# A tall matrix product with row sums: bf16 products on three-part weights against float32r products on two-part weights

## The edit

Every product is now made in float32r, a 4-byte type. W becomes two parts, a float32r copy and the float32r rest, with two columns of ones in front, so the moving operand has 258 columns instead of 385. TensorE no longer reads x out of the DMA's ring: VectorE copies it, two tiles at a time, into a ring of four float32r tiles (`x_ring`), and after the copy and the check the DMA slot is free. VectorE makes both parts of W as well. ScalarE alone checks the low halves of the ring's x. For the last tiles (five instead of six) ScalarE converts x bank by bank (`x_last`) ahead of the products, and VectorE does six of the eight checks of those banks, two of them after the last output is computed. The ring has 24 tiles in pieces of six, and then pieces of 5, 4, 3, 2, 2, 1, 1, 1, 1. The head tile with its own buffers is gone.

```diff
+F32R = mybir.dt.float32r
...
-LOW, TOP = 0, 1
-PARTS = 3
...
-UNIT = 3
-SLOTS = 6
-RING = SLOTS * UNIT
-ROUNDS = 5
-UNITS = ROUNDS * SLOTS
-LOOP = UNITS * UNIT
-PIECES = (3, 3, 4, 4, 4,
-          4, 4, 4, 3, 3,
-          4, 4, 4, 3, 3,
-          3, 3, 3, 3, 2, 2, 2,
-          2, 2, 2, 2, 2, 1, 1, 1, 1, 1, 1, 1, 1)
-LAST = 6
+LOW = 0
+SUM = 2
+UNIT = 2
+SLOTS = 2
+DEEP = SLOTS * UNIT
+RING = 24
+PIECE = 6
+MAIN = 3 * RING
+TAIL = (5, 4, 3, 2, 2, 1, 1, 1, 1)
+PIECES = (PIECE,) * (MAIN // PIECE) + TAIL
+LOOP = MAIN + sum(TAIL)
+UNITS = LOOP // UNIT
+W_LAST_BEHIND = MAIN // PIECE - 1
+LAST = 5
 FINAL = tuple((b, 0, LAST) for b in range(7)) + ((7, 0, 4), (7, 4, LAST))
-CHECKED = ((0, 2), (2, 4), (4, 6), (6, 7), (7, 8), (8, 9))
+CHECKED = tuple((b, b + 1) for b in range(7)) + ((7, 9),)
 PAIRS = ((0, 2), (2, 4), (4, 6), (6, 7), (7, 8))
-POOL_PAIRS = 2
-ALONE = LAST - UNIT
+POOL_PAIRS = 3
+DVE_CHECKS = 6
...
         xw = sb("xw", [P, RING, ROW], F32)
-        xw_head = sb("xw_head", [P, B + (1 + UNIT) * L], F32)
-        xw_short = sb("xw_short", [P, ROW], F32)
-        w_alone = sb("w_alone", [P, ALONE * L], F32)
+        xw_short = sb("xw_short", [P, 1, ROW], F32)
+        w_last = sb("w_last", [P, LAST, L], F32)
         x_final = sb("x_final", [P, BANKS, LAST, P], F32)
-        w_rest = sb("w_rest", [P, 4, UNIT * L], F32)
-        parts_head = sb("parts_head", [P, 1, N], BF16)
-        parts_short = sb("parts_short", [P, 1, N], BF16)
-        parts = sb("parts", [P, SLOTS, UNIT, N], BF16)
-        parts_alone = sb("parts_alone", [P, ALONE, N], BF16)
-        low_max = sb("low_max", [P, 2 * CHECKS], F32)
-        dve_out = sb("dve_out", [P, 2, UNIT * DVE_WORDS // 2], BF16)
-        act_out = sb("act_out", [P, 2, 2 * LAST * P], BF16)
+        x_ring = sb("x_ring", [P, DEEP, B], F32R)
+        parts = sb("parts", [P, DEEP, N], F32R)
+        x_last = sb("x_last", [P, BANKS, LAST, P], F32R)
+        parts_last = sb("parts_last", [P, LAST, N], F32R)
+        low_max = sb("low_max", [P, CHECKS], F32)
+        dve_out = sb("dve_out", [P, 2, LAST * P // 2], BF16)
+        act_out = sb("act_out", [P, 2, UNIT * B], BF16)
...
         @block.gpsimd
         def _(pool):
-            nc.gpsimd.memset(parts_head[:, :, ONES:N], 1.0)
-            nc.gpsimd.memset(parts_short[:, :, ONES:N], 1.0)
-            nc.gpsimd.memset(parts[:, :, :, ONES:N], 1.0)
-            nc.gpsimd.memset(parts_alone[:, :, ONES:N], 1.0)
+            nc.gpsimd.memset(parts[:, :, 0:SUM].bitcast(F32), 1.0)
+            nc.gpsimd.memset(parts_last[:, :, 0:SUM].bitcast(F32), 1.0)
             nc.gpsimd.memset(one[:, :], 1.0)
             nc.gpsimd.memset(low_max[:, :], 0.0).then_inc(ones_set, 1)
             for k, n in enumerate(PIECES):
                 pool.wait_ge(piece_in[k], 16)
-                for j in range(n):
-                    pool.sem_inc(slot_in[FIRST_TILE[k] % RING + j], 1)
+                pool.sem_inc(tiles_in, n)
...
         @block.sync
         def _(sp):
-            sp.dma_start(xw_short[0:short, :], edge(1)).then_inc(short_in, 16)
-            sp.dma_start(xw_head[:, :], edge(0)).then_inc(head_in, 16)
+            sp.dma_start(xw_short[0:short, 0, :], edge(0)).then_inc(short_in, 16)
             for k, n in enumerate(PIECES):
-                last_unit = (FIRST_TILE[k] + n - 1) // UNIT
-                if last_unit >= SLOTS:
-                    sp.wait_ge(products_done, used(last_unit - SLOTS))
-                    sp.wait_ge(dve_checked, used(last_unit - SLOTS))
-                    sp.wait_ge(act_checked, used(last_unit - SLOTS))
+                last_tile = FIRST_TILE[k] + n - 1
+                if last_tile >= RING:
+                    sp.wait_ge(ring_checked, used((last_tile - RING) // UNIT))
+                    sp.wait_ge(x_ready, in_ring(last_tile - RING))
                 j = FIRST_TILE[k] % RING
                 sp.dma_start(xw[:, j:j + n, :], piece(k)).then_inc(piece_in[k], 16)
-            sp.dma_start(w_alone[:, :], edge(2)).then_inc(alone_in, 16)
+                if k == W_LAST_BEHIND:
+                    sp.dma_start(w_last[:, :, :], tiles(edge(1), LAST)).then_inc(w_last_in, 16)
             for k, (b, j0, j1) in enumerate(FINAL):
-                sp.dma_start(x_final[:, b, j0:j1, :], tiles(edge(3 + k), j1 - j0)).then_inc(final_in[k], 16)
+                sp.dma_start(x_final[:, b, j0:j1, :], tiles(edge(2 + k), j1 - j0)).then_inc(final_in[k], 16)
...
         @block.scalar
         def _(act):
-            def top_part(words, parts, rows=P):
-                nc.scalar.activation(parts[0:rows, :, 0:L], top(words), ACT.Copy)
-            def mid_part(parts, n, buf, rows=P):
-                rest = top(tiles(w_rest[0:rows, buf, 0:n * L], n))
-                return nc.scalar.activation(parts[0:rows, :, L:2 * L], rest, ACT.Copy)
-            def split(words, parts, n, buf, count, rows=P):
-                top_part(words, parts, rows)
-                act.wait_ge(rest_done, count)
-                mid_part(parts, n, buf, rows).then_inc(top_parts_done, 1)
             def low_sum(words, col, buf, rows=P):
                 n, f = words.shape[1:]
                 return nc.scalar.activation(tiles(act_out[0:rows, buf, 0:n * f], n), low(words), ACT.Copy,
-                                            accum_out=low_max[0:rows, bass.ds(CHECKS + col, 1)])
+                                            accum_out=low_max[0:rows, bass.ds(col, 1)])
             act.wait_ge(short_in, 16)
-            split(tiles(xw_short[0:short, B:ROW], 1), parts_short, 1, SHORT_REST, SHORT_SPLIT, rows=short)
-            act.wait_ge(head_in, 16)
-            split(tiles(w_head, 1), parts_head, 1, HEAD_REST, HEAD_SPLIT)
-            split(tiles(w_unit_0, UNIT), parts[:, 0, :, :], UNIT, UNIT_0_REST, UNIT_0_SPLIT)
             act.wait_ge(ones_set, 1)
-            low_sum(tiles(xw_short[0:short, DVE_WORDS:B], 1), 1, 1, rows=short).then_inc(act_checked, 5)
-            low_sum(tiles(xw_head[:, DVE_WORDS:B], 1), 0, 0).then_inc(act_checked, 1)
-            def unit_parts(i, s):
-                u = SLOTS * i + s
-                act.wait_ge(slot_in[UNIT * s + UNIT - 1], i + 1)
-                act.wait_ge(products_done, used(u + 1 - SLOTS))
-                split(unit_w(s), parts[:, (s + 1) % SLOTS, :, :], UNIT, (s + 1) % 2, unit_split(u + 1))
-            def unit_check(i, s):
-                u = SLOTS * i + s
-                act.wait_ge(act_checked, used(u - 2))
-                low_sum(unit_x(s, DVE_WORDS), u + 2, (s + 1) % 2).then_inc(act_checked, 1)
-            with act.Fori(0, ROUNDS - 1) as i:
+            low_sum(xw_short[0:short, :, 0:B], 0, 1, rows=short).then_inc(ring_checked, 2)
+            def check_unit(base, i, s):
+                u = base // UNIT + SLOTS * i + s
+                act.wait_ge(tiles_in, UNIT * u + UNIT)
+                act.wait_ge(ring_checked, used(u - 2))
...
+            with act.Fori(0, MAIN // RING) as r:
+                with act.Fori(0, RING // DEEP) as i:
+                    for s in range(SLOTS):
+                        check_unit(RING * r, i, s)
+            with act.Fori(0, sum(TAIL) // DEEP) as i:
                 for s in range(SLOTS):
-                    unit_parts(i, s)
-                    unit_check(i, s)
-            for s in range(SLOTS):
-                unit_parts(ROUNDS - 1, s)
-                if s + 1 < SLOTS:
-                    unit_check(ROUNDS - 1, s)
-            act.wait_ge(alone_in, 16)
-            top_part(tiles(w_alone, ALONE), parts_alone)
-            act.wait_ge(alone_rest_done, 1)
-            mid_part(parts_alone, ALONE, ALONE_REST).then_inc(alone_top_parts_done, 1)
-            unit_check(ROUNDS - 1, SLOTS - 1)
+                    check_unit(MAIN, i, s)
+            for k, (b, j0, j1) in enumerate(FINAL):
+                act.wait_ge(final_in[k], 16)
+                nc.scalar.activation(x_last[:, b, j0:j1, :], x_final[:, b, j0:j1, :],
+                                     ACT.Copy).then_inc(x_last_ready, 1)
...
-                low_sum(tiles(last_words(c)[:, dve_share(c):], 1), 2 + UNITS + c,
-                        (c + 1) % 2).then_inc(act_checked, 1)
+                act.wait_ge(ring_checked, used(UNITS - 1))
+                low_sum(tiles(last_words(c), 1), 1 + UNITS + c, c % 2).then_inc(act_checked, 1)
...
-            check(0)
-            check(1)
-            check(2)
-            check(3)
-            check(4)
-            scale(2)
-            check(5)
+            check(6)
             scale(3)
+            check(7)
...
         def _(dve):
-            def rest_of(words, n, buf, rows=P):
-                return nc.vector.tensor_tensor(tiles(w_rest[0:rows, buf, 0:n * L], n), words, top(words), ALU.subtract)
-            def lo_part(parts, n, buf, rows=P):
-                words = tiles(w_rest[0:rows, buf, 0:n * L], n)
-                return nc.vector.tensor_tensor(parts[0:rows, :, 2 * L:3 * L], words, top(words), ALU.subtract)
-            def rest(words, n, buf, rows=P):
```

(199 more changed lines are left out.)

7 lines of the change are left out of this document (2 added, 5 removed).

## The program it belongs to

```python
# x: (1024, 12500) float32 holding 0.0 or 1.0; W: (128, 12500) float32, normal / sqrt(12500)
entities = jnp.einsum('be,le->bl', x, W)
s = jnp.sum(x, axis=1)
s_safe = jnp.where(s != 0, s, 1.0)
scale = jnp.where(s != 0, 1.0 / s_safe, 1.0)
y = entities * scale[:, None]          # (1024, 128) float32
```

## The kernel as it stood

| | us |
|---|---|
| median of 3 runs (lowest to highest) | 147.78 (147.65 to 148.23) |
| the profiled execution's own time | 147.63 |
| its span in the profile | 145.8 |
| PE busy | 133.4 (91%) |
| PE weight loads busy | 76.6 (53%) |
| VectorE busy | 82.8 (57%) |
| ScalarE busy | 66.9 (46%) |
| read from HBM | 57.60 MB, 399 GB/s over the span |

### Its profile

One profiled execution on the slowest core, in us unless ns is written; L12 is line 12 of the kernel. 1 busy time (PEld: TensorE's weight loads), 2 busy tenths in 40 slices (PEclk: granted clock), 3 DMA queues, 4 the chain that ended last, 5 costly groups with the idle time before them and its releaser, 6 DMA issues.

```text
span 145.8 us, 2417 instructions
## 1 busy us (share of the span) xinstructions
PE 133.4 (91%) x785; PEld 76.6 (53%) x785; DVE 82.8 (57%) x159; ACT 66.9 (46%) x148; POOL 2.9 (2%) x14
## 2 busy tenths in 40 slices
PE   0599969599999999989999999999999999999990
PEld 0245635355555555545656655565556655565550
DVE  0445642529716596462479655566381837566894
ACT  3444540508504565252267533445461715456682
POOL 1000000000000000000000000000000000000060
PEclk9999999999999999999999999999999999999999
DMA  4999999999999999999999999999999999999913
GB/s 145 420 425 460 410 415 454 415 415 440 437 410 436 426 425 427 450 415 425 418 428 425 428 423 425 432 422 422 420 427 414 432 403 417 410 404 401 385 65 108
DMA packets 7447, 58.18 MB, mean 399 GB/s; under 512 B 830, under 2 KB 1726, under 8 KB 3986
## 3 DMA queue, kind: packets, MB, share of 16 engines
q1 hardware_dynamic: 7442, 58.13, 95.8%
HBM read 57.60 MB, written 0.52 MB: 399 GB/s over the span
## 4 chain that ended last, share of the span: by engine, by line
PE 53%; DMA 42%; SPq 2%; DVE 1%; issue 1%; POOLq 0%
PE acc L493 53%; DMA xw<-loop 42%; SPq L239 1%; DVE y_sum L444 0%; SPq L230 0%; SPq L231 0%; DVE any_low L472 0%; DVE row_sum L438 0%; PE acc L539 0%; DVE inexact L474 0%; DVE row_sum L441 0%; POOLq L220 0%; DVE y L467 0%
## 5 line engine op out<-in xcount | busy, mean ns | idle before, releaser
L493 PE MATMUL acc<-parts,xw 128*128 128x385 bf16 x720 | 120.0, 328 | 3.9 <-POOLq L220 3.5
L493 PEld LDWEIGHTS acc<-parts,xw 128*128 128x128 bf16 x720 | 69.6, 98 | 54.4 <-POOLq L220 6.1
L370 DVE TENSOR_TENSOR w_rest<-xw 128x384 f32<-128x384 f32 x30 | 16.7, 558 | 51.9 <-POOLq L220 51.9
L294 ACT ACTIVATE parts<-xw 128x384 bf16<-128x384 bf16 x30 | 15.7, 525 | 65.0 <-POOLq L220 63.0
L385 DVE SCALAR_TENSOR_TENSOR dve_out<-xw 128x1152 bf16<-128x1152 uint16 x30 | 40.6, 1352 | 0.0
L307 ACT ACTIVATE act_out<-xw 128x768 bf16<-128x768 uint16 x30 | 24.8, 827 | 0.0
L374 DVE TENSOR_TENSOR parts<-w_rest 128x384 bf16<-128x384 f32 x31 | 17.4, 561 | 2.9
L298 ACT ACTIVATE parts<-w_rest 128x384 bf16<-128x384 bf16 x31 | 16.3, 527 | 4.9 <-DVE w_rest L370 3.1
L493 PE MATMUL acc<-parts_short,xw_short 84*128 84x385 bf16 x8 | 2.7, 522 | 5.3 <-ACT parts_short L298 5.3
L307 ACT ACTIVATION_READ_ACCUMULATOR act_out<-xw (+1 forms) x30 | 5.6, 186 | 0.0
L307 ACT ACTIVATE act_out<-x_final 128x768 bf16<-128x768 uint16 (+3 forms) x6 | 4.7, 779 | 1.5 <-issue 1.5
(11 more groups left out here) (42 smaller groups left out, 17.0 us busy)
## 6 DMA issues: line engine op xcount, KB each, us to landing
xw<-loop SPq DMA_DIRECT2D x9, 2304.0 KB, 19.1
xw<-loop SPq DMA_DIRECT2D x10, 1728.0 KB, 19.2
xw<-loop SPq DMA_DIRECT2D x8, 1152.0 KB, 18.4
xw<-loop SPq DMA_DIRECT2D x8, 576.0 KB, 19.2
x_final<-ends SPq DMA_DIRECT2D x7, 384.0 KB, 14.6
xw_head<-ends SPq DMA_DIRECT2D x1, 768.0 KB, 4.9
out<-y SPq DMA_DIRECT2D x3, 128.0 KB, 1.7
xw_short<-ends SPq DMA_DIRECT2D x1, 378.0 KB
```

The costliest lines, as they stand in the source:

```text
L294: nc.scalar.activation(parts[0:rows, :, 0:L], top(words), ACT.Copy)
L370: return nc.vector.tensor_tensor(tiles(w_rest[0:rows, buf, 0:n * L], n), words, top(words), ALU.subtract)
L493: return nc.tensor.matmul(acc[:, b, 0:N], x, parts, start=first, stop=last)
```

## Measured

New time over old: 0.9976, so close to no change.

| | before | after |
|---|---|---|
| median, us (lowest to highest of 12 runs each) | 147.65 (147.24 to 148.23) | 147.29 (146.86 to 148.12) |
| ratio after / before (95% interval) | | 0.9976 (0.9965 to 0.9987) |
| span of the profiled execution, us | 145.8 | 145.0 |
| PE busy, us | 133.4 | 106.6 |
| PE weight loads busy, us | 76.6 | 100.0 |

The kernel became faster by 0.24%, 0.36 us, where 1.9 us were forecast. TensorE lost 27 us of busy time, and the end hardly noticed.

What follows compares the result with a forecast made beforehand. It took the DMA stream as the limit, with PE almost level and trailing behind it. Terms -2.0 - 0.4 + 1.2 = -1.2 us, and perhaps 0.7 more off, gave 147.8 - 1.9 = 145.9 us, range 143.3 to 152.0.

Steps and rivals of the forecast that it cites:

- TensorE holds the kernel before back: From 100 us on: PE is always busy, so the change removes what PE adds behind the stream; products from 164 to 110 ns.
- The stream ends near 138 us, as before: End of the input stream: the bytes stay the same, so it should end near 138 us, unchanged.
- The last product near 140.4 us: Behind the stream: last ring check (2.1 us), then nine conversions; the last product ends near 140.4 us against 142.4 before.
- perhaps 0.7 more from larger pieces: Input stream: larger DMA pieces perhaps take off another 0.7 us, beyond the -1.2 us of the other terms.
- the -2.7 us of both terms: Up to the last product: -2.0 us for its earlier end, and perhaps 0.7 us more off from larger pieces.
- ScalarE is the chain at the end: After the stream: ScalarE's last ring check (2.1 us), then nine conversions at about the pace of arrival, set the last product.
- The tail behind the last product: Last product to span's end: 3.4 us, less 0.4 for two parts instead of three, plus 1.2 for VectorE's two late checks.
- The rates in the middle: Mid-kernel: product 110 ns, weight loads 98 ns hidden, VectorE at most 3.1 or about 1.8 us per two tiles (2.78 us).
- the prediction's rival: TensorE: float32r products slower or loads not overlapped, 208 ns each, kernel about 178 us; slower by over 0.5% given 0.28.

## Afterwards

### Why the prediction was wrong in size

The main cause of the outcome: the kernel is bound by the arrival of its 57.6 MB of input, and behind the last bytes stand several chains that end within a few tenths of a microsecond of each other. The change relieved TensorE, which was one of them and worth little alone, and put ScalarE's conversions in its place; what made the kernel faster is the larger DMA pieces, which bring the input earlier. The measurement that shows it: with the whole change but pieces of three tiles the kernel took 148.28 us, 1.0037 (1.0025 to 1.0050) times the kernel before; with pieces of six it took 147.29, 0.9976 (0.9965 to 0.9987). The pieces are worth 0.0061 x 147.7 = 0.9 us, and with pieces of three the rest of the change costs 0.55 us.

The steps one by one.

**TensorE holds the kernel before back: this failed.** The prediction took PE's full business from 100 us on as proof that relieving it would pay for all that it trails behind the stream. With every product of the kernel before but those of the short first tile narrowed from 385 to 257 columns (the top part of W left out of the sums), and nothing else touched, PE's busy time fell from 133.4 to 102.0 us, its last product came 0.97 us earlier (141.42 instead of 142.39), and the time fell by only 0.3 us (ratio 0.9980, 0.9967 to 0.9992). The lines of VectorE in the kernel before say why:

```profile
140.72 0.95 DVE L444 TENSOR_REDUCE y_sum<-acc 128x256 f32<-128x768 f32 x1
141.77 0.55 DVE L444 TENSOR_REDUCE y_sum<-acc 128x128 f32<-128x384 f32 x1
142.56 0.55 DVE L444 TENSOR_REDUCE y_sum<-acc 128x128 f32<-128x384 f32 x1
```

The finishing of the banks (row sums, reduction, reciprocal) fills VectorE from 139.2 us to the last output, with gaps of less than 0.1 us, so VectorE is nearly as late as TensorE. Shortening these reductions as well moved the time by another 0.16 us only, which the intervals don't separate from nothing: ScalarE's last check (142.80) and last scaling (143.09) and the store behind it came next. A busy share of 100% showed one engine at its limit, not that it was the only one.

**The stream ends near 138 us, as before: this failed, twice.** It was read from the rate of the slices. With narrow products TensorE's weight loads still wait for x_final up to 139.9 us. The last piece of the kernel before was issued at 129.4 us and took 11.2 us, so it landed near 140.6; TensorE was 1.8 us behind its input, and not 142.4 - 138 = 4.4. And the end of the stream did not stay: in the kernel after the same sum gives 128.2 + 10.7 = 138.9, 1.7 us earlier.

**The last product near 140.4 us: the number held (140.54) by luck.** The prediction had it 4.4 us behind the stream before and 2.4 after, a gain of 2.0 us from relieving TensorE. Measured, it is 1.8 us behind the last landing before and 140.54 - 138.9 = 1.6 after: nearly the whole lead of 1.85 us comes from the earlier landing. With pieces of three the last landing is at 128.7 + 11.2 = 139.9 and the last product at 141.58, 1.7 us behind it. So 1.0 us of the landing belongs to the larger pieces, and 0.7 to what else the change did to the layout of the input (no head tile, other small pieces at the end, five last tiles instead of six); which of these it was is not shown. Narrow products alone, without conversions, ended 0.6 us behind the last landing (141.42 against 129.6 + 11.2 = 140.8). The prediction booked the 2.0 us as relief of TensorE and then took off "perhaps 0.7 more from larger pieces": the size of that term was about right (0.9), but the measured 140.54 holds it already. Against the -2.7 us of both terms stands -1.85, and this 0.85 us is about half of the missed amount.

**ScalarE is the chain at the end: half right.** Its check of the last two ring tiles does delay the conversions; without it the time was 146.75 us, 0.55 us less. But its conversions then waited for the landings and ended at 139.82 instead of 139.74 us in the profiled executions, so the 1.9 us of that chain cannot be had by removing it.

**The tail behind the last product: mis-sized, +0.8 forecast, +1.05 in the span.** From the last product to the end of the span the kernel before took 3.4 us and the kernel after 145.0 - 140.54 = 4.5. VectorE's two late checks are there (0.92 us of chain), but leaving them out gained only 0.3 us, and the intervals overlap, because a second chain stands beside the flag that tells whether a low half was not zero: GpSimd scales three pairs of banks instead of two, until 138.00 + 3.67 = 141.67 us, and the third pair's store, with two more in order behind it, is issued after that, by 142.99. In all eight kernels of this study the span ends 1.7 to 1.9 us after the later of two marks, the flag and the last store's issue; in the kernel before these were 0.06 us apart. That the third pair on GpSimd is what keeps the stores late was read from these lines and not tried.

**The rates in the middle: slower than taken on TensorE, and of no weight.** A float32r product was taken at 110 ns; 32 products spanned 4.06 us, 127 ns each, against 164 for the wider bf16 ones. Weight loads were taken at 98 ns and became twice as long (195 ns), but stayed mostly under the products, so that neither 208 ns a product nor the 178 us of the prediction's rival came about. The Trainium skill, "TensorE: Matmul & The Clock Gate", section "Weight-path perf modes", says that the fast weight load is on only for types other than FP32, and measures it at about 2x: the loads of float32r, which the trace writes as f32, agree, 195 to 98. The same schedule in bfloat16 took 147.09 us, not to be told from 147.29, though its granted clock was lower (0.94 against 0.99), so that the slower products and loads cost nothing that could be measured. VectorE's copy of 2,048 float32 columns took 1.22 us, 0.60 ns a column, at the fast end of the forecast. The Trainium skill, "VectorE: DVE Perf Modes", section "The perf-mode tier table", lists 1227 ns for such a copy at twice the base rate, and the trace agrees: the conversion to float32r does not lose it.

The account by spans: -1.7 (the last landing, 1.0 of it by the pieces) - 0.15 (the last product behind it) + 1.05 (tail) = -0.8 us, which is the 145.8 to 145.0 of the profiles. The median device time fell by 0.36 us only; most of the rest lies outside the span (below). What the cost of 0.55 us is made of is settled in part: ScalarE's last ring check (0.55 us when left out) is clear of the intervals, the late checks (0.3 us) are not, and whether the two add up was not tried.

### What to carry to other kernels

When one engine is 100% busy at the end and the DMA queue too, ask for each engine behind the last bytes when it would be done if the busy one were free; here narrowing the products by a third was worth 0.3 us. Read the end of an input stream from the landing of its last piece and not from the rate of the slices, and count a gain at the landing once. Where the stream is the limit, try the size of its pieces: here it (1.8 against 3.5 MB, with rows of 13.8 against 27.6 KB in each partition) was worth 0.9 us, three times as much as a third of TensorE's columns.

### What the hardware showed that was not expected

- Pieces of 1.8 and 3.5 MB differ: 7012 against 5283 packets, and 16.0 against 16.2 to 16.3 MB moved in the first 40 us, at a DMA share near 1.00 in both. The last landing was at 139.9 us with pieces of 1.8 MB, and at 138.9 to 139.3 in four versions with pieces of 3.5. Whether the packets or the order in which the queues are fed make it is open.
- Device time minus span was 1.8 us for the kernel before (medians 147.67 and 145.9 in the later runs) and 2.1 us for the kernel after (147.29 and 145.2). So 0.3 us of the gain in the span is lost before the first or after the last recorded instruction. The version with pieces of three has 148.28 - 146.3 = 2.0. The cause is open.
- With less work for TensorE the granted clock fell in places: a mean of 0.973 for the kernel before with narrow products, and 0.944 for the schedule in bfloat16, against 1.000 for the kernel before and 0.994 for the float32r kernel, in the profiled executions. The float32r kernel, with TensorE 73% busy, kept its clock in eleven of twelve runs (0.99 and more); the twelfth had 0.781 and took 148.12 us, the longest of them. What decides it was not tried.
